# Down-projection weights of an expert pair: two pieces of 6 and 5 column blocks in place of three of 4, 4 and 3

### What does this kernel compute?

```python
shared_out = _silu_and_mul(xf @ shared_w1.T) @ shared_w2.T
...
gate_up = jnp.einsum('th,eoh->teo', xf, w1)     # w1: (16, 2*704, 1024)
act = _silu_and_mul(gate_up)
moe_out = jnp.einsum('te,tei,ehi->th', combine, act, w2)   # w2: (16, 1024, 704)
return (moe_out + shared_out).reshape(B, S, Hd)
```

### What was edited?

The columns of a pair come in two pieces, of 6 and of 5 blocks, with one buffer each; the buffers together stay at 12 blocks. The first is loaded from step 6 of the pair before, the second from step 0 of the pair itself. A run of contiguous bytes in memory becomes 768 or 640 bytes long, where it was 512 or 384.

```diff
+COL_BLOCKS = (6, 5)
+
+
 def ffn_load_cols(sp, f, c, src):
 
-    n = min(4, JB - 4 * c) * Q
+    n = COL_BLOCKS[c] * Q
     for a in range(4):
-        sp.dma_start(f.nat_c[a * Q:(a + 1) * Q, c, :, 0:n], src(a, 4 * c * Q, n)).then_inc(f.cols_loaded[c], 16)
+        sp.dma_start(f.nat_c[a * Q:(a + 1) * Q, c, :, 0:n], src(a, c * COL_BLOCKS[0] * Q, n)).then_inc(f.cols_loaded[c], 16)
...
                     cols = shared_cols if q is SHARED else expert_cols(w2, q)
-                    if j in (0, 4):
-                        ffn_load_cols(sp, f, 1 + j // 4, cols)
-                    elif j == 8 and next_cols is not None:
+                    if j == 0:
+                        ffn_load_cols(sp, f, 1, cols)
+                    elif j == COL_BLOCKS[0] and next_cols is not None:
                         ffn_load_cols(sp, f, 0, next_cols)
...
             def turn_cols(q, j):
-                c, jj = j % JB // 4, j % JB % 4
+                c, jj = divmod(j % JB, COL_BLOCKS[0])
...
-            f.nat_c = sb("nat_c", [P, 3, DM // Q, 4 * Q])
+            f.nat_c = sb("nat_c", [P, 2, DM // Q, COL_BLOCKS[0] * Q])
...
-            f.cols_loaded = [sem(f"ffn_cols{c}") for c in range(3)]
+            f.cols_loaded = [sem(f"ffn_cols{c}") for c in range(2)]
```

### What does the profiler show before the change?

How to read it: one execution, slowest core, us unless ns; L and a number is a source line. 1 busy time by engine, 2 the same in 40 slices (tenths; PEclk the granted TensorE clock), 3 DMA queues, 4 the chain that set the end, 5 groups by cost and what they waited for, 6 DMA issues and landing times. The chain is left out here.

```text
span 2329.2 us, 38212 instructions
## 1 busy us (share of the span) xinstructions
PE 2080.0 (89%) x13302; PEld 1848.1 (79%) x13302; DVE 1563.4 (67%) x2506; ACT 951.3 (41%) x1355; POOL 770.7 (33%) x501
## 2 busy tenths in 40 slices
PE   5999999699999972799999969999989899998988
PEld 4888888588888861688787848888889888888987
DVE  4345444535454451799999958887888888787886
ACT  3445444334444440343443324444434444443443
POOL 1123112112231210466666613333333333333332
PEclk9999999899999985899999979999999999999999
DMA  4111211211112112445545349999899999989994
GB/s 139 38 63 45 72 45 59 100 55 45 63 53 64 36 42 38 117 117 127 128 115 135 91 80 177 162 162 180 157 169 175 171 164 172 174 156 170 172 167 90
DMA packets 351532, 261.19 MB, mean 112 GB/s; under 512 B 68800, under 2 KB 342208, under 8 KB 351488
## 3 DMA queue, kind: packets, MB, share of 16 engines
q1 hardware_dynamic: 351488, 260.62, 55.4%
HBM read 259.51 MB, written 1.05 MB: 112 GB/s over the span
## 5 line engine op out<-in xcount | busy, mean ns | idle before, releaser
L1426 ACT ACTIVATE f_w_hi<-f_wt 128x1024 fp32r<-128x1024 f32 x297 | 315.2, 1061 | 465.5 <-DVE f_wt L1469 404.0
L70 PE MATMUL bank<-t_xn_hi,f_w_hi 128*128 128x256 f32 x1584 | 445.8, 281 | 19.9 <-DVE f_w_lo L1484 19.9
L71 PE MATMUL bank<-t_xn_lo,f_w_hi 128*128 128x256 f32 x1584 | 443.4, 280 | 0.0
L72 PE MATMUL bank<-t_xn_hi,f_w_lo 128*128 128x256 f32 x1584 | 443.3, 280 | 0.0
L1397 POOL TENSOR_TENSOR f_w_lo<-f_wt,f_w_hi 128x1024 fp32r<-128x1024 f32 x99 | 237.7, 2401 | 538.5 <-ACT f_w_hi L1426 538.5
L70 PEld LDWEIGHTS bank<-t_xn_hi,f_w_hi 128*128 128x128 f32 x1584 | 299.6, 189 | 28.1 <-DVE f_w_lo L1484 23.9
L71 PEld LDWEIGHTS bank<-t_xn_lo,f_w_hi 128*128 128x128 f32 x1584 | 299.8, 189 | 3.9
L1469 DVE STREAM_TRANSPOSE f_wt<-f_nat 128x512 f32<-128x512 f32 x396 | 256.3, 684 | 66.3 <-DMA f_nat<-in_L_ffn_w 50.0
L72 PEld LDWEIGHTS bank<-t_xn_hi,f_w_lo 128*128 128x128 f32 x1584 | 299.5, 189 | 0.0
L238 POOL TENSOR_TENSOR a_w_lo<-a_w_nat,a_w_hi 128x2048 fp32r<-128x2048 f32 x32 | 147.6, 4613 | 379.7 <-ACT a_w_hi L289 373.2
L1484 DVE TENSOR_TENSOR f_w_lo<-f_wt,f_w_hi 128x1024 fp32r<-128x1024 f32 x198 | 241.9, 1237 | 4.0 <-ACT f_w_hi L1426 3.0
(11 more groups left out here) (239 smaller groups left out, 4691.8 us busy)
## 6 DMA issues: line engine op xcount, KB each, us to landing
f_nat<-in_L_ffn_w SPq DMA_DIRECT2D x352, 256.0 KB, 5.8
m_nat<-in_L_attn_in_proj_w SPq DMA_DIRECT2D x256, 128.0 KB, 4.4
f_nat_c<-in_L_ffn_w SPq DMA_DIRECT2D x64, 512.0 KB, 11.7
a_w_nat<-in_L_xattn_Wq SPq DMA_DIRECT2D x16, 1024.0 KB, 5.2
a_w_nat<-in_L_xattn_Wo SPq DMA_DIRECT2D x16, 1024.0 KB, 4.9
m_nat_c<-in_L_attn_out_proj_w SPq DMA_DIRECT2D x32, 512.0 KB, 5.4
f_nat_c<-in_L_ffn_w SPq DMA_DIRECT2D x32, 384.0 KB, 8.6
f_nat<-in_L_ffn_shared_w SPq DMA_DIRECT2D x44, 256.0 KB, 6.8
```

Of the source, the lines that this page charges most:

```text
L70: pe.matmul(out, sh, mh, start=first and i == 0, stop=False)
L71: pe.matmul(out, sh, ml, start=False, stop=False)
L72: mm = pe.matmul(out, sl, mh, start=False, stop=last and i == n - 1)
L1426: act.activation(f.w_hi[:, s, w, :], f.wt[:, w, :], ACT.Copy).then_inc(w_hi_done, 1)
```

### How long did it take before?

| what | value |
|---|---|
| time, median of 3 | 2328.29 us |
| the profiled execution: its span | 2329.2 us |
| TensorE busy, whole span | 2080.0 us (89%) |
| VectorE busy, whole span | 1563.4 us (67%) |
| 1500 to 1600 us, a stretch of the expert stage | TensorE 95.52 us, VectorE 81.18 us, DMA share 1.00, 171 GB/s |
| 1600 to 2300 us: VectorE's wait for `f_nat` from `w1` | 36.1 us, 11 times, longest 3.4 us |
| one pair, 1668.6 to 1771.6 us: the same wait | 6.6 us, 2 times, longest 3.4 us |
| column pieces issued in that pair | from 1678.01, 1707.29 (4 blocks each) and 1745.14 us (3 blocks) |

### Faster or slower?

Change in run time: +2.7%.

The kernel after takes 2394.22 us (median of 4 runs, 2391.94 to 2397.64) against 2329.95 us for the kernel before, measured beside it (4 runs, 2328.27 to 2334.84): a ratio of 1.0271, with a 95% interval of 1.0253 to 1.0288. The profiled execution spans 2392.4 us (before 2329.2).

A forecast was written before the change was run, and what follows sets the result against it. The prediction took late rows of weights behind column pieces to bound the expert stage. Added waits of 28 and 50 us made 78 us, or 38 us with faster columns; it took 55 us, forecasting 2383 us, range 2347 to 2412 us.

The forecast's parts named there:

- rows of weights arriving late behind a piece: Expert stage: engines wait only for rows landing late behind a piece of columns, 6.6 us in one pair.
- the piece of 3 blocks cost nothing: Expert stage: VectorE doesn't wait behind the piece of 3 blocks, so the change removes a piece that cost nothing.
- The wait behind the piece of step 0: Expert stage, VectorE: grows by one block in 9 pairs, 9 x 3.1 = 28 us.
- The wait behind the piece for the next pair: Expert stage, VectorE: grows by two blocks in 8 pairs, 8 x 6.2 = 50 us.
- The allowance for longer runs of bytes: Column loads: going from 176 to 203 GB/s would make the added waits 38 us, not 78; likeliest 55 us.
- The way to the other side: Expert stage: total DMA queue work sets the time; saves 3.5% of 930 us at most, near 2300 us; faster 6%.
- the columns themselves arrive in time: Expert stage: column transpositions get their pieces steps ahead in both versions; no size given.

### Why was the prediction right?

Main cause: the change puts longer pieces of columns (of the down-projection weights) into the one DMA queue, issued by SyncE, that also carries the rows of the next steps (gate and up weights). The rows issued behind a piece land later, and VectorE's waits for them went from 56.9 to 124.6 us; the kernel went from 2329.95 to 2394.22 us. With the same two pieces issued one quarter per step in place of at once, those waits were 0.5 us and the kernel took 2267.61 us.

- That rows of weights arriving late behind a piece set the stage's loss: right. Issuing the pieces in quarters took away 124.1 us of waits and 125.5 us of the span. That SyncE itself stands still while it issues a piece is not the cause: with each transfer cut in two it was held 15.4 us in place of 9.2, and the rows behind a piece landed only 0.4 us later.
- That the piece of 3 blocks cost nothing, so that dropping it gains nothing: right. All waits behind such pieces in the kernel before sum to 1.2 us. The lead is about 12.3 us, from SyncE's first issue of a step's rows to VectorE's first transposition of them where nothing is late.
- The wait behind the piece of step 0, one block longer, was to grow by 9 x 3.1 = 28 us. It grew from 28.5 to 56.3 us, by 27.8. The 3.1 us a block were read from the landings of single transfers (11.7 and 8.6 us), and a piece is four of them. Whole pieces of 4 and 3 blocks took 16.9 and 13.4 us from the first issue to the last landing, and the rows behind a piece of 5 blocks landed 25.2 us after the piece's issue, behind one of 4 blocks 22.1 us (medians), again 3.1 us apart. So the size was right, though the row that it was read from shows another quantity.
- The wait behind the piece for the next pair, two blocks longer, was to grow by 8 x 6.2 = 50 us. It grew from 27.3 to 67.6 us, by 40.3, or 2.5 us a block: mis-sized by 10 us. The first block more cost the 3.1 us, the second only 2.1: the rows behind a piece of 6 blocks landed 27.3 us after the piece's issue. Why the sixth block is cheaper isn't known.
- The allowance for longer runs of bytes was mis-sized. The forecast took 78 us at the old rate of columns and 38 us if they came at the rate of rows, and settled at 55 without a reason for this point between them; that takes off 23 us. The two terms measured 68 us together. With the runs cut to half their length in the same order the kernel took 2402.47 us, so the longer runs, with half the transfers, were worth 8 us. The Trainium skill, "DMA: Bandwidth & Descriptors", section "Specifications", puts the minimum for line rate at 512 bytes; the longer runs of 768 and 640 bytes against 384 and 256 gave only these 8 us, and a whole piece landed 0.3 us sooner. The time forecast, 2383 us, was 11 us low mainly for this reason, inside its range.
- The way to the other side, that the total work of the queues sets the time so that longer runs make the kernel faster: it didn't happen. (Its price was put at 3.5% of 930 us; by the forecast's own two rates, 176 and 203 GB/s for 5.8 MB of columns a pair, it is 4.4 us of a pair's 103, some 40 us over nine pairs, and the kernel would have ended near 2289 us, not 2300.) The DMA share fell from 0.95 to 0.86 over the stage while the time rose, and with quarters the queues carried 182 GB/s where the kernel before, in windows of 100 us from 1500 to 2200 us, carried 167 to 171. A DMA share near 1 was no proof of a limit: the queues worked in bursts, and between them they paused until SyncE's next turn, as from 1740 to 1744 us in the kernel before, where the share was 0.10.
- That the columns themselves arrive in time: right; in neither trace does a column transposition wait for its piece.

A second account of the same loss, whether the transfers merely lack bandwidth while a piece is in flight, doesn't hold for the bulk of it: with the pieces issued whole by ScalarE, VectorE waited for no row at all. The kernel still took 2400.94 us, as ScalarE stood still 8 us at each of 17 issues. These stops also gave the rows more time; but all rows of a step had landed at most 13.2 us after their issue began, against the lead of 12.3, so bandwidth shared with a piece explains 1 us of a wait at most (an estimate), not 6 to 8.

The forecast took a microsecond of VectorE's waits for one of the kernel's time. The waits grew by 67.7 us and the span by 63.2, close, but the way there was not in the forecast. TensorE's waits, from 1397 us, before and after:

```profile
PE bank L70 <- DVE f_a_lo L1499: 38.6, 21, 2.1
PE bank L70 <- DVE f_w_lo L1484: 17.9, 16, 2.6
...
PE bank L70 <- DVE f_w_lo L1487: 85.9, 17, 7.4
PE bank L70 <- DVE f_a_lo L1502: 8.8, 15, 2.0
```

They grew from 56.5 to 94.7 us, by 38.2. Most of the rest is slower work: TensorE's busy time in the stage grew from 865.66 to 889.91 us, by 24.3, for as many matmuls, while the mean granted clock fell from 0.99 to 0.94. Busy time is modelled, so this split is an estimate, and no run isolates the clock.

One lever was not tried. The kernel before keeps the rows of step j of a pair in buffer j mod 3, with 11 steps a pair. So for steps 0 to 8 the buffer of step j + 2 was last used by step j - 1, not by step j for which SyncE waits; only at steps 9 and 10 does that wait free it. The code would allow most rows to be issued a step earlier, and what that longer lead is worth no run here shows.

### What carries over to other kernels?

In a queue that carries both urgent and patient loads, the size of the largest burst of patient ones mattered here, and their count and the length of their runs hardly: compare the lead of the urgent load with the work that can stand in front of it. Here merging transfers past that lead cost a wait each time; cutting them into one part per step, with the same buffers, took 126.6 us off here (2394.22 to 2267.61), and ended 61 us below the kernel before. Moving the patient loads to a computing engine's queue frees the order but may stop that engine at the issue, so look at how long the issue takes first.

### What did the runs show of the hardware that was not expected?

- Issue isn't free. The issue of four transfers of 768 KB took SyncE 9.0 to 9.8 us and ScalarE 8.8 to 9.7 us, in ScalarE's case with no transfer of its own shortly before. A single one of them per step, behind four row transfers, took SyncE 0.32 us (median; at most 1.2), as its timeline in the kernel with quarters shows:

```profile
1642.79 0.32 SPq L1331 DMA_DIRECT2D f_nat_c<-in_L_ffn_w  x1
```

- TensorE's clock falls in these waits. In the kernel after, TensorE stood idle 5.94 us and restarted at a granted clock of 0.50; matmuls of 256 columns then began 0.21 us apart, where they began 0.12 us apart before the gap, for about 5 us. TensorE's timeline:

```profile
1703.37 0.28 PE L71 MATMUL bank<-t_xn_lo,f_w_hi 128*128 128x256 f32 x1
1703.48 0.28 PE L72 MATMUL bank<-t_xn_hi,f_w_lo 128*128 128x256 f32 x1
1709.70 0.58 PE L70 MATMUL bank<-t_xn_hi,f_w_hi 128*128 128x256 f32 x1 [5.94 <-DVE f_w_lo L1487]
1710.08 0.42 PE L71 MATMUL bank<-t_xn_lo,f_w_hi 128*128 128x256 f32 x1
1710.30 0.42 PE L72 MATMUL bank<-t_xn_hi,f_w_lo 128*128 128x256 f32 x1
```

  In the kernel before, gaps of 0.97 and 2.04 us around 1704 and 1709 us left the granted clock at 1.00. The Trainium skill, "TensorE: Matmul & The Clock Gate", section "Part 1: The HAM clock gate", says that the clock follows how busy TensorE has lately been, and both readings agree.
